# The S4 kernel's angles in turns, its magnitudes as 32 scaled exponentials, its coefficients multiplied beforehand

### Which function is being tuned?

```python
A = -jnp.exp(inv_A_real) + 1j * A_imag           # (128 heads, 64 modes)
dtA = A * dt[:, None]
Cc = Bc[None] * Cc * (jnp.exp(dtA) - 1.0) / A
V = jnp.exp(dtA[:, :, None] * ell)               # ell = 0 .. 1023
K = 2.0 * jnp.einsum('chn,hnl->chl', Cc, V).real
h = jnp.concatenate([K, txt], axis=1)            # 640 tokens, 1024 features
h = h + mixer(layernorm(h))                      # u = silu(conv(x @ W_u)), scan over tokens, gate
h = h + experts(layernorm(h))
```

### Which lines change?

The frequency (angle per step) is folded into one turn and scaled to turns once, on 128x128 values. Then the 2048 angles per partition of a half are one product, and each of `own` and `swp` is two operations: round to a whole turn, subtract. The sine's scale and bias turn turns into radians and choose sine or cosine. The magnitudes are 32 ScalarE exponentials of 128x128 with the step as immediate scale, instead of two GpSimd products of 128x2048 and two exponentials. GpSimd multiplies B, C and 1/A beforehand; the last complex product, with exp(dtA) - 1, moves to VectorE, as does GpSimd's half of the sign product. `s4_positions` moves to after chunks 6 and 9, the sines one chunk or more ahead, and the order of the sigmoids, the transposition of the S4 tile and the early products with W_x is changed.

```diff
-PI_MAX = 3.1415925
+TURN = 6.2831845
...
-S4_AFTER = (9, 12)
-WX_BEFORE = 8
+S4_AFTER = (6, 9)
+WX_WITH = 12
+CST_S4 = 6
...
-                act.activation(own[x], own[x], ACT.Sin).then_inc(sin_ok, 1)
+                act.activation(own[x], own[x], ACT.Sin, scale=-TURN, bias=own_bias).then_inc(sin_ok, 1)
                 act.wait_ge(arg_ok, 2 * x + 2)
-                act.activation(swp[x], swp[x], ACT.Sin, scale=nsgn).then_inc(sin_ok, 1)
+                act.activation(swp[x], swp[x], ACT.Sin, scale=-TURN, bias=swp_bias).then_inc(sin_ok, 1)
+            def magnitudes():
+                act.wait_ge(z_ok, 1)
+                for v in range(NV):
+                    last = act.activation(mag[:, :, v], small["zr"][:], ACT.Exp, scale=float(S4_STEPS[v]))
+                last.then_inc(mag_ok, 1)
...
-            for x in range(2):
-                act.wait_ge(mag_arg, x + 1)
-                act.activation(mag[:, heads[x]], mag[:, heads[x]], ACT.Exp).then_inc(mag_ok, 1)
+            magnitudes()
...
-            for c in range(DC - 4):
+            for c in range(DC - 5):
                 early_u(c)
+                if c == 0:
+                    sines(0)
                 if c == 1:
-                    sines(0)
-                if c == 4:
                     sines(1)
                     act.preload_act_table_set("natural_log_exp_and_others")
-            early_u(DC - 4)
             act.wait_ge(cst_ld, DMA * CST)
             sigmoids(jobs[0:2])
+            early_u(DC - 5)
+            sigmoids(jobs[2:4])
+            root(S4_TILE)
+            early_u(DC - 4)
+            sigmoids(jobs[4:6])
             early_u(DC - 3)
-            root(S4_TILE)
-            sigmoids(jobs[2:6])
+            sigmoids(jobs[6:10])
+            early_u(DC - 2)
             transposed(S4_TILE)
-            early_u(DC - 2)
-            sigmoids(jobs[6:8])
+            sigmoids(jobs[10:12])
             early_u(DC - 1)
-            sigmoids(jobs[8:12])
-            done = 12
+            sigmoids(jobs[12:14])
+            done = 14
             for c in range(0, DC, 2):
                 warm_u(c)
                 warm_u(c + 1)
-                count = 4 if c == 2 else 2
-                sigmoids(jobs[done:done + count])
-                done += count
+                sigmoids(jobs[done:done + 2])
+                done += 2
             squares(EARLY)
             sigmoids(jobs[done:])
             roots(EARLY)
...
-            s = small
-            pool.wait_ge(z_ok, 2)
-            for x in range(2):
-                pool.tensor_tensor(mag[:, heads[x]], over_v(s["zr"][:, heads[x]], NV),
-                                   lv.unsqueeze(1).broadcast_to([P, HH, NV]), ALU.mult).then_inc(mag_arg, 1)
-            link(pool.tensor_scalar(s["ca"][:], cr, sgn, 1.0, ALU.mult, ALU.mult))
-            link(pool.tensor_scalar(s["cb"][:], ci, -1.0, 1.0, ALU.mult, ALU.mult))
...
-                pool.tensor_tensor(tmp[:, back].rearrange("p h (x y) -> p h x y", x=NB1),
-                                   swp[x][:, back, NA:NA + NB1].unsqueeze(3).broadcast_to(shape),
-                                   h_sg[:, back].unsqueeze(2).broadcast_to(shape), ALU.mult).then_inc(e2_sw, 1)
...
-                complex_product("mr", "mi", v["nr"], ni, v["inr"], v["ini"])
-                complex_product("gr", "gi", br[:, hs], bi[:, hs], v["mr"], v["mi"])
-                link(pool.tensor_scalar(v["gr"], v["gr"], 2.0, 1.0, ALU.mult, ALU.mult))
-                link(pool.tensor_scalar(v["gb"], v["gi"], nsgn, 2.0, ALU.mult, ALU.mult))
-                complex_product("wr", "wi", v["gr"], v["gb"], v["ca"], v["cb"])
-                pool.sem_inc(w_coef, 1)
+            s = {k: t[:] for k, t in small.items()}
...
+            pool.wait_ge(s4_ld, DMA * S4_LOADS)
+            complex_product("gr", "gi", br, bi, cr, ci)
+            pool.wait_ge(inv_ok, 2)
+            complex_product("mr", "mi", s["gr"], s["gi"], s["inr"], s["ini"])
+            link(pool.tensor_scalar(s["q1r"], s["mr"], sgn, 2.0, ALU.mult, ALU.mult))
+            link(pool.tensor_scalar(s["q1i"], s["mi"], sgn, 2.0, ALU.mult, ALU.mult))
+            link(pool.tensor_scalar(s["q2r"], s["mr"], -2.0, 1.0, ALU.mult, ALU.mult))
+            link(pool.tensor_scalar(s["q2i"], s["mi"], -2.0, 1.0, ALU.mult, ALU.mult))
+            pool.sem_inc(q_ok, 1)
...
-            link(dve.tensor_tensor(s["den"][:], s["den"][:], s["sq"][:], ALU.add))
-            link(dve.reciprocal(s["rden"][:], s["den"][:]))
-            link(dve.scalar_tensor_tensor(out=s["inr"][:], in0=s["are"][:], scalar=-1.0, in1=s["rden"][:],
-                                          op0=ALU.mult, op1=ALU.mult))
-            link(dve.scalar_tensor_tensor(out=s["ini"][:], in0=aim, scalar=-1.0, in1=s["rden"][:],
-                                          op0=ALU.mult, op1=ALU.mult))
...
+            turns, freq = s["d0"][:], s["freq"][:]
+            link(dve.tensor_scalar(turns, s["zi"][:], float(1 / (2 * np.pi)), ROUND, ALU.mult, ALU.add))
+            link(dve.tensor_scalar(turns, turns, -ROUND, None, ALU.add))
+            link(dve.scalar_tensor_tensor(out=freq, in0=turns, scalar=-TWO_PI_HI, in1=s["zi"][:], op0=ALU.mult, op1=ALU.add))
+            link(dve.scalar_tensor_tensor(out=freq, in0=turns, scalar=-TWO_PI_MID, in1=freq, op0=ALU.mult, op1=ALU.add))
+            link(dve.scalar_tensor_tensor(out=freq, in0=turns, scalar=-TWO_PI_LO, in1=freq, op0=ALU.mult, op1=ALU.add))
+            link(dve.tensor_scalar(freq, freq, float(1 / (2 * np.pi)), None, ALU.mult))
...
-                link(dve.tensor_tensor(th, over_v(s["zi"][:, hs], NV), lv.unsqueeze(1).broadcast_to([P, HH, NV]), ALU.mult))
-                link(dve.tensor_scalar(kk, th, float(1 / (2 * np.pi)), turns, ALU.mult, ALU.add))
-                link(dve.tensor_scalar(kk, kk, ROUND, -ROUND, ALU.add, ALU.add))
-                link(dve.scalar_tensor_tensor(out=own_x, in0=kk, scalar=-TWO_PI_HI, in1=th, op0=ALU.mult, op1=ALU.add))
-                link(dve.scalar_tensor_tensor(out=own_x, in0=kk, scalar=-TWO_PI_MID, in1=own_x, op0=ALU.mult, op1=ALU.add))
-                link(dve.scalar_tensor_tensor(out=own_x, in0=kk, scalar=-TWO_PI_LO, in1=own_x, op0=ALU.mult, op1=ALU.add))
-                link(dve.tensor_scalar(own_x, own_x, quarter_turn, PI_MAX, ALU.add, ALU.min))
-                link(dve.tensor_scalar(own_x, own_x, -PI_MAX, None, ALU.max))
-                dve.tensor_scalar(swp_x, own_x, nsgn, float(np.pi / 2), ALU.mult, ALU.add).then_inc(arg_ok, 1)
-                dve.wait_ge(arg_ok, 2 * x + 1)
-                link(dve.tensor_scalar(kk, swp_x, PI_MAX, float(-2 * np.pi), ALU.is_gt, ALU.mult))
-                link(dve.tensor_tensor(swp_x, swp_x, kk, ALU.add))
-                dve.tensor_scalar(swp_x, swp_x, -PI_MAX, PI_MAX, ALU.max, ALU.min).then_inc(arg_ok, 1)
+                link(dve.tensor_tensor(th, over_v(freq[:, heads[x]], NV), lv.unsqueeze(1).broadcast_to([P, HH, NV]), ALU.mult))
+                for t, (values, quarter) in enumerate(((own[x], own_turn), (swp[x], swp_turn))):
+                    link(dve.tensor_scalar(kk, th, quarter, ROUND, ALU.add, ALU.add))
+                    dve.scalar_tensor_tensor(out=values, in0=kk, scalar=-ROUND, in1=th, op0=ALU.add, op1=ALU.subtract).then_inc(arg_ok, 1)
+                    dve.wait_ge(arg_ok, 2 * x + t + 1)
+            angles(0)
+            norm, square, inverse = s["d0"][:], s["d1"][:], s["nr"][:]
+            link(dve.tensor_tensor(norm, s["are"][:], s["are"][:], ALU.mult))
+            link(dve.tensor_tensor(square, aim, aim, ALU.mult))
+            link(dve.tensor_tensor(norm, norm, square, ALU.add))
+            link(dve.reciprocal(inverse, norm))
+            dve.scalar_tensor_tensor(out=s["inr"][:], in0=s["are"][:], scalar=-1.0, in1=inverse,
+                                     op0=ALU.mult, op1=ALU.mult).then_inc(inv_ok, 1)
+            dve.scalar_tensor_tensor(out=s["ini"][:], in0=aim, scalar=-1.0, in1=inverse,
+                                     op0=ALU.mult, op1=ALU.mult).then_inc(inv_ok, 1)
+            angles(1)
+            dve.wait_ge(mag_ok, 1)
             for x in range(2):
                 hs, own_x, swp_x = heads[x], own[x], swp[x]
-                dve.wait_ge(mag_ok, x + 1)
                 for t, values in enumerate((own_x, swp_x)):
                     dve.wait_ge(sin_ok, 2 * x + t + 1)
                     link(dve.tensor_tensor(values, values, mag[:, hs], ALU.mult))
...
-                front = slice(0, HH // 2)
-                shape = [P, HH // 2, NB1, NB2]
-                link(dve.tensor_tensor(tmp[:, front].rearrange("p h (x y) -> p h x y", x=NB1),
-                                       swp_x[:, front, b1].unsqueeze(3).broadcast_to(shape),
-                                       h_sg[:, front].unsqueeze(2).broadcast_to(shape), ALU.mult))
-                dve.wait_ge(e2_sw, x + 1)
+                link(dve.tensor_tensor(by_place(tmp), swp_x[:, :, b1].unsqueeze(3).broadcast_to(shape),
```

(108 more changed lines are left out.)

### What does the profiler show before the change?

The page is one execution under the profiler, slowest core; times in us unless marked ns, Lnnn a source line. Parts: engine busy times, 40 slices in busy tenths (PEclk is TensorE's granted clock), DMA queues, the critical chain, the costliest instruction groups (busy, mean ns, idle before and its releaser), DMA issues. The chain is left out here.

```text
span 775.2 us, 8871 instructions; the slowest of 8 cores (762.7 to 775.2 us)
## 1 busy us (share of the span) xinstructions
PE 624.1 (81%) x2206; PEld 323.3 (42%) x2206; DVE 671.7 (87%) x1433; ACT 426.1 (55%) x904; POOL 490.4 (63%) x232
## 2 busy tenths in 40 slices
PE   4979875998953477977878988887988898888897
PEld 3634342557821233433434434443443443443443
DVE  6999695999933499999999999999999999996632
ACT  2423000466643357767867777787787787762100
POOL 0401946235514498988998898898898889891100
PEclk9989988899975679689979999999999999998999
DMA  8212221227339810600000002020010200004401
GB/s 257 72 54 82 81 55 55 58 66 226 114 26 221 211 39 8 239 30 29 0 30 30 0 30 83 1 84 29 23 62 28 86 1 28 1 1 133 155 28 41
DMA packets 21139, 54.18 MB, mean 70 GB/s; under 512 B 4992, under 2 KB 8448, under 8 KB 20448
## 3 DMA queue, kind: packets, MB, share of 16 engines
q1 hardware_dynamic: 20368, 51.05, 22.5%
q10 hardware_dynamic: 720, 2.57, 1.2%
HBM read 51.70 MB, written 1.92 MB: 69 GB/s over the span
## 5 line engine op out<-in xcount | busy, mean ns | idle before, releaser
L870 POOL TENSOR_TENSOR drive<-du,raw_bc 128x1280 f32<-128x1280 f32 (+1 forms) x129 | 367.9, 2878 | 44.5 <-DMA c_bc<-bc_scr 21.8
L903 DVE TENSOR_TENSOR_SCAN state<-full_decay,s,drive 128x320 f32<-128x320 f32 x256 | 225.1, 879 | 0.0
L805 ACT ACTIVATE warm_decay<-span,a_par 128x320 f32<-128x320 f32 x256 | 135.7, 530 | 135.1 <-DVE s4T L896 128.5
L1005 PE MATMUL y_ps<-prod,ident 128*128 128x320 f32 x256 | 109.7, 516 | 56.2 <-DVE prod L909 56.0
L896 DVE SCALAR_TENSOR_TENSOR s4T<-warm_decay,drive 128x320 f32<-128x320 f32 x256 | 120.5, 471 | 26.6 <-issue 17.5
L807 ACT ACTIVATE full_decay<-span,a_par 128x320 f32<-128x320 f32 x256 | 131.2, 513 | 0.0
L581 PE MATMUL u_ps<-xnT,w_place 128*128 128x512 f32 (+1 forms) x304 | 116.5, 546 | 4.5 <-ACT raw_bc L249 4.5
L1005 PEld LDWEIGHTS y_ps<-prod,ident 128*128 128x128 f32 x256 | 44.1, 205 | 124.4 <-DVE prod L909 113.1
L958 PE MATMUL dt_ps<-xnT,w_g_sb 128*128 128x320 f32 x256 | 94.4, 452 | 0.0
L581 PEld LDWEIGHTS u_ps<-xnT,w_place 128*128 128x128 f32 x304 | 55.3, 201 | 63.7 <-issue 58.3
L982 PE MATMUL unit_ps<-w_place,u_all 128*128 128x512 f32 (+1 forms) x156 | 67.8, 605 | 0.8 <-DVE u_all L920 0.8
(11 more groups left out here) (231 smaller groups left out, 847.3 us busy)
## 6 DMA issues: line engine op xcount, KB each, us to landing
w_place<-in_w_u SPq DMA_DIRECT2D x32, 512.0 KB, 4.0
w_g_sb<-in_w_g SPq DMA_DIRECT2D x16, 512.0 KB, 3.4
w_place<-in_w_out SPq DMA_DIRECT2D x4, 1024.0 KB, 5.2
raw_bc<-bc_scr SPq DMA_DIRECT2D x2, 1280.0 KB, 23.7
w_place<-in_w_out SPq DMA_DIRECT2D x2, 1280.0 KB, 12.4
w_place<-in_rows ACTq DMA_DIRECT2D x4, 512.0 KB, 6.8
w_a_sb<-in_w_a SPq DMA_DIRECT2D x1, 2048.0 KB, 13.6
w_b_sb<-in_w_b SPq DMA_DIRECT2D x1, 2048.0 KB, 18.3
```

Of the source, the lines that this page charges most:

```text
L805: act.activation(warm_decay, span[:, c % 2, rest], ACT.Exp, scale=a_par[:, k:k + 1]).then_inc(wexp_ok, 1)
L870: pool.tensor_tensor(drive[:, k % RING_U:k % RING_U + many], du[:, c % 2].unsqueeze(1).broadcast_to([P, many, TOK]), b_bc[:, n:n + many], ...
L903: dve.tensor_tensor_scan(state[k % 2], full_decay[k % 2], drive[:, k % RING_U, WARM:], s0[:, k % N:k % N + 1], ALU.mult, ALU.add).then_inc ...
L1005: pe.matmul(y_ps, ident[:], prod[k % RING_C], start=False, stop=(n == N - 1)).then_inc(sum_ok, 1)
```

### How long did it take before?

| | us |
|---|---|
| median of 3 runs | 782.55 (777.93 to 783.63) |
| span of the profiled execution (slowest core; others from 762.7) | 775.2 |
| VectorE busy, whole span | 671.7 (87%) |
| TensorE busy | 624.1 (81%) |
| GpSimd busy | 490.4 (63%) |
| ScalarE busy | 426.1 (55%) |
| VectorE busy in the stretch 40 to 80 us | 39.17 |
| TensorE busy in the stretch 120 to 140 us | 11.70 |
| ScalarE, one exponential of 128x128 (L277) | 0.29 |

### What did the forecast say?

VectorE's S4 work bounds the front stage first, then TensorE: savings of 22 less 2, 15 and some 4 us end S4 near 95; the sum is 26 us, less 1 for the denser end, giving 757.5 us, 747 to 768 in 8 of 10.

### What happened to the run time?

Faster: a run takes 3.2% less time than it did.

The changed kernel measured 757.8 and 759.6 us against 782.8 us for the kernel before: ratio 0.968, 95% interval 0.961 to 0.976.

A forecast was written before the change was run, and what follows sets the result against it.

The forecast's parts named there:

- The angles, 22 us less 2 for folding: Front stage, VectorE: twelve angle operations per half become five, 20.6 to 9.6 us; 22 us less for both halves, folding costs 2.
- The coefficients and the sign product, 15 us: Front stage, VectorE: 7.88 us wait per half goes, sign product whole sooner, short operations give back 1.8; 15 us for both.
- GpSimd's long products for the magnitudes, 4 us: Front stage: without these long products beside them, two small VectorE operations should give back some 4 us.
- TensorE as the new limit: 39 us become 26: Front stage: half 1's positions start near 95 to 97, six 7.1 us chunks follow, late projections begin at 142 to 143.
- The 32 exponentials hide, at 0.3 us each: Front stage, ScalarE: the 32 exponentials, 0.3 us each, hide behind the first chunks.
- The rival, GpSimd's short products holding VectorE by 3.3 us each (808 us): Front stage: 16 products cost VectorE 53 us, S4 ends at 148, time about 808; slower by over 1% given 0.02.
- The scan behind is the same and only moves: After the front stage: the scan stays the same and only moves; no size of its own.

### Why was the prediction right, and the term it left out?

The main cause of the gain is the shorter S4 work on VectorE, in front of which TensorE stood in program order. The last S4 operation on VectorE moved from 134.4 to 95.4 us, and the end of the front stage by 26.7 us, from 221.4 to 194.7 (means of 8 cores). Where the clock at the end hardly fell, the time followed: on one chip the new arithmetic in the old order, whose front stage ended at 195.7 us, took 752.5 us against 779.1, 26.6 us less. For the changed kernel itself the forecast of 757.5 us, beside 757.8 and 759.6 measured, is closer than its steps were, and in part by luck: the forecast counts from a median (782.6) that is 4.6 us above the one execution of the kernel before that was profiled (777.9), and in the changed kernel a lower clock at the end, which nobody forecast, took some 7 us back.

**The angles, 22 us less 2 for folding.** Right. Five operations took 9.6 us for half 0, as forecast, and 10.0 for half 1. With the old angles alone put back, VectorE's chain ended 20 us later than in the changed kernel, the front stage 19 to 20 us later (214.8 us, against 194.7 and 195.7 in its two traces), and the time was 774.3 us, 0.993 of before.

**The coefficients and the sign product, 15 us.** Right, at most slightly too large: with both back on GpSimd VectorE's chain ended 13.4 us later, the front stage 14 to 15 us later, and the time was 767.0 us, 0.984 of before.

**GpSimd's long products for the magnitudes, 4 us.** Right in kind, too small in size: in the trace before, the two operations took 3.61 and 2.63 us instead of about 0.3 each, which is 5.6 us and not 4. With the products back, two 128x128 operations of VectorE stretched from 0.23 and 0.29 to 3.58 and 3.63 us, its chain ended 6.3 us later and the front stage 5.3. By the Trainium skill, "SBUF — State Buffer", section "SBUF: two separate sides", VectorE and GpSimd share a pair of ports by an exclusive lock held for the whole instruction; the trace agrees, with 3.6 us for short operations beside a GpSimd product of 3.6 us. Each put back alone, the three parts lengthen VectorE's chain by 20.4, 13.4 and 6.3 us (the last against the second trace of the changed kernel, made on the same chip), 40 in all; the whole change shortened it by 39.0.

**TensorE as the new limit: 39 us become 26.** Right in size. Half 1's positions started at 96.85 us on the slowest core (95 to 97 forecast), the late projections at 143.54 (142 to 143 forecast). TensorE is the limit only from those positions on: ahead of them it still waited 3.26 us for VectorE, and so each part put back came through at full length. Six chunks behind the positions instead of three cost some 21 us of the 39, and the eight early products no longer ahead of the late projections gave about 9 back: 27 us in all. The new order alone (the sines left in their old places), with the old arithmetic, made the kernel slower: 792.2 and 794.7 us, 1.018 of before. The old order with the new arithmetic measured 0.965 of before, no worse than the changed kernel's 0.968 and 0.966, with the same end of the front stage (195.7 us); there VectorE stood idle for 12.59 us until the positions of half 0 were done. So the arithmetic brings the gain and the order brings none that can be seen. By the Trainium skill, "PSUM — Partial Sum Buffer", section "Engine vs sequencer instructions", matmuls start and complete in program order. The new order with the old arithmetic agrees: TensorE stood for 27.32 us ahead of the first positions, while chunks that need nothing of S4 stood behind them.

**The 32 exponentials hide, at 0.3 us each.** Right: they took 7.62 us together, 0.24 each. The first copy out of PSUM came 3 us later than before (31.58 against 28.53 us) and TensorE did not wait for it; its one wait for a copy was 0.86 us where it had been 4.53.

**The rival, GpSimd's short products holding VectorE by 3.3 us each (808 us).** It did not come about. Beside VectorE's long operations it was GpSimd that got slow (up to 2.4 us for 128x128), and VectorE's operations of 2.29 us became 2.43. The products were ready at 50.8 us and needed at 65.

**"The scan behind is the same and only moves."** This step missed for the profiled execution, whose slowest core gained 19.2 us where its front stage had gained 25.5. The scan did move nearly unchanged (from the end of the front stage to the first transposition of the output stage 499.8 us before, 497.2 after), but the output stage at the end was longer. The same stretch of 56 us at the end, before and after, by windows of the slowest core (window, length, then busy time and count of TensorE's matmuls, of its weight loads, of VectorE, ScalarE and GpSimd, then the granted clock, the DMA share, GB/s):

```profile
719.00:775.00 56.00, 48.06 (x214) 23.87 (x214) 22.85 (x69) 6.59 (x16) 2.48 (x2) 1.00 0.20 67
```

```profile
700.00:756.00 56.00, 50.04 (x171) 23.04 (x170) 16.49 (x58) 4.93 (x12) 0.00 (x0) 0.81 0.07 24
```

The same eight matmuls of that stage, before and after:

```profile
728.24 7.13 PE L1255 MATMUL z_ps<-w_a_sb,o_xnT 128*128 128x512 f32 x16
```

```profile
700.40 8.69 PE L1253 MATMUL z_ps<-w_a_sb,o_xnT 128*128 128x512 f32 x16
```

At a mean granted clock of 0.81 of 2.4 GHz, these eight matmuls of 128x512 took 8.69 us where they took 7.13, and the stage from its first transposition to the end took 62.5 us instead of 53.6. In this execution four cores (2 to 5) had 0.80 to 0.81 there and took 61.8 to 62.5 us for the stage, the other four 0.98 to 1.00 and 52.6 to 53.6. The slowest of those four spans 748.5 us, 7.5 less than the slowest core. The same four cores were low in both traces of the changed kernel and in that with the old magnitudes. Of the kernels with parts or the order put back the other four, all on a chip of their own, did not show it, three of them in the new order; there one core at most was lower, at 0.93 for 58 us. Whether it belongs to the change is not shown, and there is a sign against it: the kernel before, on the chip where the changed kernel was timed again, had the same cores 2, 3, 4 and 5 slower at a lower mean clock in one run (779.7 to 784.2 us at 0.896 to 0.911, others 759.7 to 773.9 at 0.915 to 0.928). What chooses the cores stays open.

### What carries over to other kernels?

Count what one engine must do ahead of an instruction on which another stands in program order; arithmetic that is cheaper in operations (folding the small operand once, so that the large one needs five passes instead of twelve) pays its full time there, until the other engine has no wait left. Then stop: placing TensorE's instructions earlier brought nothing with the fast arithmetic, and with the slow it cost 1.8%. Moving an instruction forward in a queue is safe only by as much as its input has moved forward.

### What did the runs show of the hardware?

Thirty-two ScalarE exponentials of 128x128 with strided output took 0.24 us each back to back, 7.6 us in all against 3.8 for the two of 128x2048. They cost 3.8 us more there, and the front stage still ended 5.3 us earlier with them, since they took 7.2 us of GpSimd products from beside VectorE.

Where VectorE and GpSimd contend, the one whose operation starts while the other's runs stands until that one ends: beside GpSimd's products of 3.6 us VectorE's 0.2 us operations took 3.6, and beside VectorE's of 2.3 us GpSimd's of about 0.5 us took up to 2.4, while VectorE lost 6%. It holds between two long operations too. Before the change, GpSimd's half of the sign product ran as

```profile
75.45 7.88 POOL L375 TENSOR_TENSOR u_all<-t_swp,t_hsg 128x2048 f32<-128x2048 f32 x1 [48.00 <-DVE t_hsg L493]
```

and VectorE's half began at 79.79 us, 3.5 us before it ended, and took 5.69. The whole product takes 4.42 us alone, so half of it should take 2.2 (an estimate), and 2.2 and 3.5 are the 5.7 measured. Of the work that was split to save VectorE time, VectorE got nothing back. One operation did not stand: VectorE's reciprocal of 128x128 ran from 23.21 us, inside GpSimd's two products for the magnitudes (19.21 to 26.68), and took 0.95 us, as it did after the change with GpSimd idle.

The output stage ran at a mean granted clock of 0.80 to 0.81 for some 60 us on four of eight cores, two of each die, with TensorE busy for 50 of 56 us, and cost about 9 us on those; on the other four of the same execution, with the same work, it ran at 0.98 to 1.00.
